# Weights of modulation and projection loaded and split in spans, other preparation moved among the first batch's work

### Which function is being tuned?

```python
mod = (_silu(L0_c) @ L0_wmod).reshape(L0_c.shape[0], 6, 1, -1)
sa, ca, ga, sb, cb, gb = (mod[:, 0], mod[:, 1], mod[:, 2], mod[:, 3], mod[:, 4], mod[:, 5])
ga = (2 * (ga >= 0) - 1) * jnp.maximum(jnp.abs(ga), 0.25)
gb = (2 * (gb >= 0) - 1) * jnp.maximum(jnp.abs(gb), 0.25)
h = _layernorm(x, axis=-1) * (1 + ca) + sa
x = x + ga * _L0_attn_ref(h, L0_attn_Wq, L0_attn_Wk, L0_attn_Wv, L0_attn_Wo)
h = _layernorm(x, axis=-1) * (1 + cb) + sb
x = x + gb * _L0_ffn_ref(h, L0_ffn_gate_w, L0_ffn_w1, L0_ffn_w2, L0_ffn_w3, L0_ffn_sw1, L0_ffn_sw2, L0_ffn_sw3)
```

### Which lines change?

The modulation weight comes in two loads (columns of the first two rows of modulation, then the other four), and `wqkv` in four spans of columns (keys, two halves of the queries, values), each split when it is there. The first two modulation rows are copied, stored and read back by themselves; the other four are copied ahead of the second span's low half, their gates computed after chunks 8 and 10, and they are stored before the swap of chunk 18. The output weight is staged in `xs` from the swap of chunk 8 on and split in four parts among heads 3 to 6 of batch 0, the gate weight at head 7. Each projection waits only for its own span. `x` of batches 2 to 7 is loaded after the output weight's split. In the first norm, two tiles are finished before the next two. GpSimd's first inverse deviation no longer waits for the small loads. After the last batch GpSimd computes the inverse deviation before the low parts of weights 4 and 5 instead of after them, and the last norm's tiles stand one expert tile later on VectorE.

The diff, with little context:

```diff
@@ -183,15 +183,14 @@
         wst = [pr[:, :, :].rearrange("p a b -> p (a b)")[:, 6 * D:6 * D + NPROJ],
-               xs[:, TT:TT + NPROJ // D, :].rearrange("p a b -> p (a b)")]
+               xs[:, 2 * TT:2 * TT + NPROJ // D, :].rearrange("p a b -> p (a b)")]
         spare = rt2[0:HI, :, :].rearrange("p a b -> p (a b)")
-        wo_st = qk_hi[:, 0:16, :].rearrange("p a b -> p (a b)").bitcast(fp32)
+        wo_st = xs[:, 4 * TT:8 * TT, :].rearrange("p a b -> p (a b)")
         wmod_st = qk_lo[:, 0:12, :].rearrange("p a b -> p (a b)").bitcast(fp32)
-        mrow = pr[0:B, :, :].rearrange("p a b -> p (a b)")[:, 0:6 * D]
-        mneg = v_hi[0:B, :, :].rearrange("p a b -> p (a b)").bitcast(fp32)[:, 0:D]
-        mabs = v_lo[0:B, :, :].rearrange("p a b -> p (a b)").bitcast(fp32)[:, 0:D]
-        mneg2 = v_hi[0:B, :, :].rearrange("p a b -> p (a b)").bitcast(fp32)[:, D:2 * D]
-        mabs2 = v_lo[0:B, :, :].rearrange("p a b -> p (a b)").bitcast(fp32)[:, D:2 * D]
+        mrow_a = pr[0:B, :, :].rearrange("p a b -> p (a b)")[:, 0:2 * D]
+        mrow_b = pt_hi[0:B, :, :].rearrange("p a b -> p (a b)").bitcast(fp32)[:, 0:4 * D]
+        msign = pt_lo[0:B, :, :].rearrange("p a b -> p (a b)").bitcast(fp32)
+        mneg, mabs, mneg2, mabs2 = (msign[:, k * D:(k + 1) * D] for k in range(4))
@@ -202,7 +201,9 @@
...
         x0_loaded, x1_loaded, x_loaded = sem("x0_loaded"), sem("x1_loaded"), sem("x_loaded")
-        wqkv_loaded, wo_loaded = sem("wqkv_loaded"), sem("wo_loaded")
+        wmod_loaded = [sem(f"wmod_loaded{k}") for k in range(2)]
+        wqkv_loaded = [sem(f"wqkv_loaded{k}") for k in range(4)]
+        wo_loaded = sem("wo_loaded")
         small_loaded = sem("small_loaded")
@@ -277,8 +278,10 @@
...
         O_BANK, LG_BANK, R_BANK = 3, 7, 6
-        SPANS = ((0, NKV * HD, WSCALE), (NKV * HD, VAT, WSCALE * SCALE), (VAT, NPROJ, WSCALE))
-        NPIECE = 3 * KK + 2
+        QMID = NKV * HD + (VAT - NKV * HD) // 2
+        SPANS = ((0, NKV * HD, WSCALE), (NKV * HD, QMID, WSCALE * SCALE), (QMID, VAT, WSCALE * SCALE), (VAT, NPROJ, WSCALE))
+        WO_PARTS = 4
+        NPIECE = 4 * KK + WO_PARTS + 1
         ROUTE = 8
@@ -383,29 +386,35 @@
...
             sp.dma_start(cT[:, :, :], c_t.rearrange("(k p) b -> p k b", p=128)).then_inc(c_loaded, 16)
-            sp.dma_start(wmod_st.rearrange("p (k n) -> p k n", k=KK),
-                         wmod.rearrange("(k p) n -> p k n", p=128)).then_inc(c_loaded, 16)
+            wm = wmod_st.rearrange("p (k n) -> p k n", k=KK)
+            wmod_k = wmod.rearrange("(k p) n -> p k n", p=128)
+            sp.dma_start(wm[:, :, 0:2 * D], wmod_k[:, :, 0:2 * D]).then_inc(wmod_loaded[0], 16)
             sp.dma_start(xs[:, 0:TT, :], xd[:, 0:TT, :]).then_inc(x0_loaded, 16)
-            for k in range(KK):
-                sp.dma_start(wst[k], wqkv_t[k * 128:(k + 1) * 128, :]).then_inc(wqkv_loaded, 16)
+            def load_span(s):
+                a, b, f = SPANS[s]
+                for k in range(KK):
+                    sp.dma_start(wst[k][:, a:b], wqkv_t[k * 128:(k + 1) * 128, a:b]).then_inc(wqkv_loaded[s], 16)
+            load_span(0)
+            sp.dma_start(wm[:, :, 2 * D:], wmod_k[:, :, 2 * D:]).then_inc(wmod_loaded[1], 16)
+            sp.dma_start(tc[:, :], tabc.rearrange("(a n) -> a n", a=1).to_broadcast([128, tabc.shape[0]])).then_inc(small_loaded, 16)
+            sp.dma_start(tok[:, :], tokc[:, :]).then_inc(small_loaded, 16)
+            def mod_rows(dst, b, a, n, done):
+                sp.dma_start(dst, mscr[bass.ds(b, 1), a * D:(a + n) * D].to_broadcast([128, n * D])).then_inc(done, 16)
+            ra, rb = (t[:, :, :].rearrange("p a b -> p (a b)") for t in (rows_a, rows_b))
+            sp.wait_ge(mod_step, 2)
+            sp.dma_start(mscr[:, 0:2 * D], mrow_a).then_inc(mod_stored, 16)
+            sp.wait_ge(mod_stored, 16)
+            mod_rows(ra, 0, 0, 2, rows_a_loaded)
+            load_span(1)
             sp.dma_start(ropes[:, :, :], rope.rearrange("c p s -> p c s")).then_inc(small_loaded, 16)
             sp.dma_start(gate_f[:, :, :], gate_t.rearrange("(k p) e -> p k e", p=128)).then_inc(small_loaded, 16)
-            sp.dma_start(tc[:, :], tabc.rearrange("(a n) -> a n", a=1).to_broadcast([128, tabc.shape[0]])).then_inc(small_loaded, 16)
-            sp.dma_start(tok[:, :], tokc[:, :]).then_inc(small_loaded, 16)
-            sp.dma_start(wo_st.rearrange("p (h d) -> p h d", h=NH),
-                         wo_t.rearrange("(h p) d -> p h d", p=128)).then_inc(wo_loaded, 16)
-            sp.wait_ge(mod_step, MODSTEPS)
-            sp.dma_start(mscr[:, :], mrow).then_inc(mod_stored, 16)
-            sp.wait_ge(mod_stored, 16)
-            def mod_rows(dst, b, a, n, done):
-                sp.dma_start(dst, mscr[bass.ds(b, 1), a * D:(a + n) * D].to_broadcast([128, n * D])).then_inc(done, 16)
-            ra, rb = (t[:, :, :].rearrange("p a b -> p (a b)") for t in (rows_a, rows_b))
-            mod_rows(ra, 0, 0, 2, rows_a_loaded)
-            mod_rows(rb, 0, 2, 3, rows_b_loaded)
-            sp.wait_ge(weights_lo_set, NPIECE)
+            load_span(2)
+            load_span(3)
             sp.dma_start(xs[:, TT:2 * TT, :], xd[:, TT:2 * TT, :]).then_inc(x1_loaded, 16)
@@ -423,8 +432,18 @@
...
                 for n in range(NKV, NQK):
+                    if b == 0 and n == 8:
+                        sp.wait_ge(weights_lo_set, 4 * KK)
+                        sp.dma_start(wo_st.rearrange("p (h d) -> p h d", h=NH),
+                                     wo_t.rearrange("(h p) d -> p h d", p=128)).then_inc(wo_loaded, 16)
+                    if b == 0 and n == NQK - 2:
+                        sp.wait_ge(mod_step, 16)
+                        sp.dma_start(mscr[:, 2 * D:], mrow_b).then_inc(mod_stored, 16)
+                        sp.wait_ge(mod_stored, 32)
+                        mod_rows(rb, 0, 2, 3, rows_b_loaded)
                     swap_halves(b, n)
                 if b == 0:
+                    sp.wait_ge(weights_lo_set, 4 * KK + WO_PARTS)
                     sp.dma_start(xs[:, 2 * TT:, :], xd[:, 2 * TT:, :]).then_inc(x_loaded, 16)
@@ -631,8 +650,8 @@
...
             pool.wait_ge(consts_set, 12)
+            inverse_std(0)
             pool.wait_ge(small_loaded, 64)
-            inverse_std(0)
             for b in range(B):
@@ -660,9 +679,9 @@
...
             nc.gpsimd.memset(zrow[:, D + 2:W], 0.0).then_inc(zero_rows_set, 1)
+            inverse_std(2 * B - 1)
             down_lo(4)
             down_lo(5)
-            inverse_std(2 * B - 1)
             for n in range(10):
@@ -695,19 +714,27 @@
...
         def _(act):
-            act.wait_ge(c_loaded, 32)
+            act.wait_ge(c_loaded, 16)
             nc.scalar.activation(cE[:, :, :], cT[:, :, :], ACT.Exp, scale=-1.0).then_inc(c_exp, 1)
-            act.wait_ge(wqkv_loaded, 32)
-            for k in range(KK):
-                for a, b, f in SPANS:
-                    nc.scalar.activation(wqkv_hi[:, k, a:b], wst[k][:, a:b], ACT.Copy,
-                                         scale=f).then_inc(weights_hi_set, 1)
-            act.wait_ge(wo_loaded, 16)
-            nc.scalar.activation(wo_hi[:, :, :].rearrange("p a b -> p (a b)"), wo_st, ACT.Copy,
-                                 scale=WSCALE).then_inc(weights_hi_set, 1)
-            act.wait_ge(small_loaded, 64)
-            nc.scalar.activation(gate_hi[:, :, :], gate_f[:, :, :], ACT.Copy, scale=WSCALE).then_inc(weights_hi_set, 1)
+            def span_hi(s):
+                a, b, f = SPANS[s]
+                act.wait_ge(wqkv_loaded[s], 32)
+                for k in range(KK):
+                    nc.scalar.activation(wqkv_hi[:, k, a:b], wst[k][:, a:b], ACT.Copy, scale=f).then_inc(weights_hi_set, 1)
+            def wo_hi_part(q):
+                w = NH // WO_PARTS
+                act.wait_ge(wo_loaded, 16)
+                nc.scalar.activation(wo_hi[:, q * w:(q + 1) * w, :].rearrange("p a b -> p (a b)"),
+                                     wo_st[:, q * w * D:(q + 1) * w * D], ACT.Copy, scale=WSCALE).then_inc(weights_hi_set, 1)
+            def gate_weights_hi():
+                act.wait_ge(small_loaded, 64)
+                nc.scalar.activation(gate_hi[:, :, :], gate_f[:, :, :], ACT.Copy, scale=WSCALE).then_inc(weights_hi_set, 1)
@@ -738,6 +765,8 @@
...
                     act.wait_ge(probs_transposed, (b * NH + h) * PTB + (n + 1))
+                    if b == 0 and h == 0 and n == 0:
+                        act.wait_ge(mod_stored, 32)
                     nc.scalar.activation(pt_hi[:, h % 2, at:at + w], ps[:, bank, 0:w], ACT.Copy,
@@ -792,6 +821,10 @@
...
                         router_exps(b - 1)
+                    if b == 0 and 3 <= h < 3 + WO_PARTS:
+                        wo_hi_part(h - 3)
+                    if b == 0 and h == 3 + WO_PARTS:
+                        gate_weights_hi()
                     if b == B - 1 and h in (9, 11):
@@ -807,8 +840,11 @@
...
+            span_hi(0)
             for m in range(2):
```

(113 more changed lines are left out.)

### Where does the old version spend its time?

The page is one execution under the profiler, slowest core; times in us unless marked ns, Lnnn a source line. Parts: engine busy times, 40 slices in busy tenths (PEclk is TensorE's granted clock), DMA queues, the critical chain, the costliest instruction groups (busy, mean ns, idle before and its releaser), DMA issues. The chain is left out here.

```text
span 1426.1 us, 29465 instructions
## 1 busy us (share of the span) xinstructions
PE 1290.3 (90%) x9791; PEld 905.7 (64%) x9791; DVE 1267.7 (89%) x2885; ACT 808.7 (57%) x2228; POOL 879.9 (62%) x1100
## 2 busy tenths in 40 slices
PE   2779999999999999999999999999998698999980
PEld 0337766766676667667666766676666576688860
DVE  5889889999999999998999999998887579899978
ACT  3249637843883487358537843882497365444430
POOL 0465458657955784787478657955774727655550
PEclk7899999999999999999999999999999899999995
DMA  6450131124103310421141124103302544444429
GB/s 248 103 143 21 27 83 41 34 60 104 32 19 93 86 35 9 114 58 35 31 112 38 35 62 103 40 2 101 79 28 102 158 128 137 111 127 128 126 65 345
DMA packets 78671, 121.32 MB, mean 85 GB/s; under 512 B 11727, under 2 KB 49746, under 8 KB 77404
## 3 DMA queue, kind: packets, MB, share of 16 engines
q1 hardware_dynamic: 66620, 96.18, 24.8%
q0 software_dynamic: 7680, 19.06, 4.0%
q10 hardware_dynamic: 4224, 4.19, 0.8%
HBM read 49.96 MB, written 29.57 MB: 56 GB/s over the span
## 5 line engine op out<-in xcount | busy, mean ns | idle before, releaser
L576 POOL TENSOR_TENSOR pr<-pr,rinv 128x512 f32<-128x512 f32 (+3 forms) x512 | 361.8, 737 | 154.7 <-DVE rinv L1002 154.1
L566 POOL TENSOR_TENSOR rot<-rot,rt 128x512 f32<-128x512 f32 x160 | 209.2, 1312 | 203.8 <-DMA rt<-rot 202.9
L733 ACT ACTIVATE pr<-ps,negm 128x512 f32<-128x512 f32 (+3 forms) x512 | 265.8, 535 | 96.5 <-DVE negm L997 96.0
L997 DVE TENSOR_REDUCE negm<-ps 128x1 f32<-128x512 f32 (+3 forms) x512 | 221.8, 479 | 22.4 <-PE ps L1475 21.6
L719 ACT CAST qk_hi<-rot 128x512 f16<-128x512 f32 x160 | 99.2, 620 | 237.4 <-POOL rot L566 237.3
L1008 DVE SCALAR_TENSOR_TENSOR pt_lo<-ps,pt_hi 128x512 f16<-128x512 f32 (+1 forms) x384 | 215.6, 590 | 4.3 <-ACT pt_hi L741 4.3
L979 DVE TENSOR_TENSOR rot<-ps,ropes 128x1024 f32<-128x1024 f32 x160 | 194.5, 1220 | 23.4 <-PE ps L1392 16.5
L741 ACT ACTIVATE pt_hi<-ps 128x512 f16<-128x512 f32 (+1 forms) x384 | 187.9, 532 | 19.0 <-PE ps L1494 14.8
L1494 PE MATMUL ps<-ident,pr 128*128 128x128 f32 x1280 | 171.2, 277 | 16.4 <-DVE pt_lo L1008 14.4
L1494 PEld LDWEIGHTS ps<-ident,pr 128*128 128x128 f32 x1280 | 139.9, 142 | 32.6 <-DVE pt_lo L1008 16.5
L1390 PE MATMUL ps<-qk_hi 128*128 128x512 f16 (+3 forms) x512 | 153.7, 300 | 6.8 <-ACT pr L733 6.8
(11 more groups left out here) (210 smaller groups left out, 3034.7 us busy)
## 6 DMA issues: line engine op xcount, KB each, us to landing
rt<-rot SPq DMA_DIRECT2D x320, 128.0 KB, 2.3
xt<-expert_in SPq DMA_DIRECT2D x80, 130.0 KB, 2.1
yk<-results SPq DMA_DIRECT2D x16, 512.0 KB, 9.0
stage<-w_t SPq DMA_DIRECT2D x4, 1408.0 KB, 6.3
expert_in<-hm_b SPq DMA_DIRECT2D x8, 512.0 KB, 6.1
xt<-expert_in SPq DMA_DIRECT2D x32, 128.0 KB, 3.1
out<-yk ACTq DMA_DIRECT2D x8, 512.0 KB, 7.0
rows_b<-mod_rows SPq DMA_DIRECT2D x8, 384.0 KB, 4.1
```

The costliest lines, as they stand in the source:

```text
L566: nc.gpsimd.tensor_tensor(rt1[:, r, :], rt1[:, r, :], rt2[:, r, :], ALU.subtract).then_inc(qk_rotated, 1)
L576: last = nc.gpsimd.tensor_tensor(p, p, rinv[:, slot, i:i + 1].to_broadcast([128, w]), ALU.mult)
L733: nc.scalar.activation(pr[:, slot, P_AT[i]:P_AT[i] + w], ps[:, bank, col:col + w], ACT.Exp, bias=negm[:, slot, i:i + 1], accum_out=rsum[:, ...
L997: nc.vector.tensor_reduce(negm[:, slot, i:i + 1], ps[:, bank, col:col + 128 * (i + 1)], AX.X, ALU.max, negate=True).then_inc(max_ready, 1)
```

### How long did it take before?

| what | us |
| --- | --- |
| median of 3 runs (lowest to highest) | 1428.44 (1426.88 to 1429.34) |
| the profiled execution's own time | 1427.75 |
| its span | 1426.1 |
| busy in the span: PE, DVE, ACT, POOL | 1290.3, 1267.7, 808.7, 879.9 |
| mean granted TensorE clock | 0.967 |
| the two last weight parts `w_lo` on POOL (L650), from 1130.05 | 8.06 |

### What did the forecast say?

The prediction took a chain of loads, modulation rows and weight splits to bound the head, then VectorE to pace batch 0's projections. Head 7 us and tail 6 us off 1428.4 gave 1415.4 us, range 1407 to 1422.

### Did it help?

The kernel needs nearly the same time, 0.45% less.

| | before | after |
| --- | --- | --- |
| median of 8 runs each (lowest to highest), us | 1427.26 (1425.22 to 1429.34) | 1420.41 (1418.67 to 1423.25) |
| ratio, 95% interval | | 0.9955 (0.9946 to 0.9964) |
| the profiled execution's own time, us | 1427.75 | 1422.92 |
| its span, us | 1426.1 | 1421.3 |
| busy in the span: DVE, ACT, POOL, us | 1267.7, 808.7, 879.9 | 1271.4, 809.3, 877.1 |

The kernel is 6.85 us faster. The profiled execution of the changed kernel is one of its slower ones, so the two traces show 4.8 us of it.

The account below looks back on a forecast made before the run.

Parts of the forecast that it names:

- The start of the head: Kernel start: modulation copy at about 9.5 us, norm's rows at 16.5, first rotary product at 26, 13 us earlier.
- The price of the moved work: Behind the first rotary product: about 9.5 us of VectorE work moved, not removed, among batch 0's projections and heads.
- the twelve gate instructions: Among batch 0's projections: gate rows moved there cost 3.5 us of VectorE work.
- the 2 MB load of the output weight: Batch 0's projections: this load ahead of the swap of chunk 8 may cost 1 us.
- The prediction's way to a slower kernel: Moved work and 2 MB load stall every following chunk's swap, TensorE's clock falls: 1432 us; chance of slower 0.03.
- The output weight among the heads: Batch 0's heads: the output weight's parts move there, where VectorE was busy 18.80 of 20.00 us; about 1.5 us hidden.
- The forecast of 7 us for the head: Kernel start and batch 0: net gain of 7 us from a 13 us earlier start, less moved work and load.
- The tail: End of attention: inverse deviation first, first expert product near 1133.5 instead of 1140.30 us; gain 6 us.
- later steps would follow their tile: Expert tiles after attention: steps behind the earlier first expert product move up with their tile, so 6 us count.

### Why the prediction got the direction right and the parts of its sum wrong

The main cause: the changed kernel is faster (1420.41 against 1427.26 us, ratio 0.9955) because the first rotary product of batch 0 starts at 25.76 us instead of 39.43, and 4.1 to 4.6 us of these 13.67 are left in the trace from the end of batch 0 on (the traced execution is a slower one of this kernel, 1422.92 us; between the medians it is 6.85 us). Most of the rest pays for VectorE work moved behind that start. With the change's tail part undone (the inverse deviation again behind GpSimd's two weight parts) nearly all of the gain stayed (1421.99 us, ratio 0.9959). With only the split of the modulation weight and its product undone, the first rotary product started at 32.54 us and the gain was gone (ratio 1.0010).

**The start of the head: right.** The prediction put the modulation copy near 9.5 us, the norm's rows at 16.5 and the first rotary product at 26. The trace shows 9.03, 16.35 and 25.76.

**The price of the moved work: its main entries missed.** The prediction took 3.5 us for the twelve gate instructions. They took 8.0 us among the projections (3.04 after chunk 8, 4.95 after chunk 10). VectorE's and GpSimd's timelines of the changed kernel show why for the second six:

```profile
56.70 0.28 DVE L983 TENSOR_SCALAR pt_lo<-pt_hi 8x256 f32<-8x256 f32 x1
56.91 1.38 DVE L984 TENSOR_SCALAR pt_lo<-pt_lo 8x256 f32<-8x256 f32 x1
58.32 1.24 DVE L986 TENSOR_SCALAR pt_lo<-pt_lo 8x256 f32<-8x256 f32 x1
59.60 1.37 DVE L988 TENSOR_TENSOR pt_hi<-pt_lo 8x256 f32<-8x256 f32 x1
```

```profile
56.88 3.82 POOL L585 TENSOR_TENSOR rot<-rot,rt 128x512 f32<-128x512 f32 x3 [7.00 <-DMA rt<-rot]
```

While GpSimd runs its three sums, each of the three gate instructions beside them lasts about as long as one sum (1.27 us) instead of 0.27 to 0.41. A fourth, after chunk 8, took 1.40 us beside a single sum. With the gates put where GpSimd is idle, the same twelve took 3.9 us.

But that placement made the kernel no faster (1424.11 us, ratio 0.9972), because a second entry was mis-sized as well. The prediction charged 1 us for the 2 MB load of the output weight ahead of the swap of chunk 8. In the queue that issues loads that swap stands right behind it:

```profile
45.75 1.64 SPq L437 DMA_DIRECT2D xs<-wo_t  x1
47.99 1.21 SPq L426 DMA_DIRECT2D rt<-rot  x1
```

The swap's sum on GpSimd starts only at 56.88, after a 7.00 us wait. With the gates elsewhere VectorE idled 7.5 us in one piece at that place; with the load moved behind the last swap too, that idle piece went away and the last rotary product came at 84.59 instead of 91.32 us. So in the changed kernel the two costs lie on top of each other: the slow gates fill the hole that the load makes. They are also linked: with only the gates moved GpSimd's sums there still came three in a row (at 63.21 us, after a wait of 8.87), and with the load moved too they came one at a time, so the three sums that slowed the gates are themselves an effect of the load. Moving the gates alone gained nothing; moving the load alone was not run. Moving both gave 1420.74 us (ratio 0.9946, 0.9932 to 0.9960), not told apart from the changed kernel. The prediction's way to a slower kernel, swaps stalled in every chunk and a falling clock of TensorE, did not come about: one swap was held back, and the mean granted clock was 0.968, against 0.967 before.

The last rotary product is then 7.52 us earlier than before: 13.67 less 3.80 of splits and 8.0 of gates, plus the 3.4 us wait for the first chunk that the splits now fill, plus about 1.9 us by which the chunks' low halves and the norm's second step are shorter (13.7 and 3.1 us instead of 14.8 and 4.0). These terms add up to 7.2 us.

**The output weight among the heads: under-counted.** The prediction spoke of 9.5 us of moved work, which beside 3.5 us of splits and 3.5 of gates leaves 2.5 for the output weight, though its low half took VectorE 4.42 us before. In four parts it took 5.9 us, 1.47 each, where VectorE is the limit:

```profile
120.26 1.49 DVE L1002 SCALAR_TENSOR_TENSOR wo_lo<-xs,wo_hi 128x1024 f16<-128x1024 f32 x1
```

A head there takes 5.20 us (the first of them 5.72) instead of 4.58, and from the head before these parts to the one behind the gate weight the lead over the kernel before shrinks from 7.2 to 4.1 us. The prediction had 2.5 us less 1.5 hidden, so 1 us, where 3.1 were lost.

The forecast of 7 us for the head stands beside a measured 5.9 (by the ratio, with the tail part undone; 5.3 by the medians). That it is so near is partly luck: the gates took 4.5 us more than forecast and the load some 6 us more (6.7 at the last rotary product, with the gates out of the way), but the two lay in the same hole and were paid once.

**The tail: the step that failed.** The prediction expected 6 us from computing the inverse deviation ahead of GpSimd's two weight parts. The first expert product did start 11.6 us earlier, at 1128.71, of which 4.6 come from the head, and VectorE's wait went from 4.74 to 0.94 us. So the step that shortens the wait was right. What failed is that later steps would follow their tile: the weight parts, which before ran mostly while VectorE stood idle, now run beside the norm. In the changed kernel, GpSimd and then VectorE:

```profile
1129.95 3.56 POOL L669 TENSOR_TENSOR w_lo<-rt,w_hi 88x1792 f16<-88x1792 f32 x1
1133.48 3.75 POOL L669 TENSOR_TENSOR w_lo<-stage,w_hi 88x1792 f16<-88x1792 f32 x1
```

```profile
1129.99 3.80 DVE L955 SCALAR_TENSOR_TENSOR hm_b<-xn,rstd,rows_b 128x256 f32<-128x256 f32 x1 [0.94 <-POOL rstd L553]
1133.72 0.41 DVE L1390 TENSOR_TENSOR xT_lo<-ps,xT_hi 128x256 f16<-128x256 f32 x1
1134.06 0.32 DVE L1406 SCALAR_TENSOR_TENSOR small<-ps,small 128x176 f32<-128x176 f32 x1
1134.30 3.21 DVE L949 SCALAR_TENSOR_TENSOR xn<-xs,mv,rows_b 128x256 f32<-128x256 f32 x1
```

The norm's instruction with two tiles in SBUF starts at 1129.99 and ends at 1133.79, with the first part; the next of its kind starts at 1134.30 and ends at 1137.5, with the second. Between them, and beside the second part, two VectorE instructions that take one operand from PSUM keep their usual 0.41 and 0.32 us. The Trainium skill, page "SBUF — State Buffer", section "Who interferes with whom", says that a VectorE instruction with two SBUF inputs contends with a GpSimd instruction that reads SBUF, and that one with at most one SBUF input doesn't, outside the two-port modes; the trace agrees (3.80 and 3.21 us against 0.41 and 0.32). The first shared expert's result came 18.8 us after the end of attention, and 19.3 before the change.

The forecast gain was there, behind one more wait. With GpSimd's parts held until the norm was done, the norm's instructions took 0.48 us and the first result came 12.1 us after the end of attention, but the kernel took 1423.29 us, as TensorE waited 5.80 us for a tile whose load was issued behind a weight staging that waits for the first part. With that staging moved behind two more tile loads as well, it took 1414.53 us, ratio 0.9899 (0.9883 to 0.9914), 8 us less than the change by the ratios.

**The sum.** 7 and 6 us were forecast, to 1415; 6.85 in all were measured, to 1420.41, inside the range of 1407 to 1422 but near its end. The head's term was about right in size, partly by luck, and nearly all of the tail's 6 us were missing: undoing the tail part cost 1.6 us by the medians and 0.6 by the ratios, not told apart from nothing.

What stays open: how much the output weight's parts would cost elsewhere among the heads, since no run moved them; what the later load of the output weight alone would give; how the 6.9 us of earlier start that are left without the split of the modulation divide among the spans of the q, k, v weight and the work moved behind them; and whether the new order of loads in the tail would gain anything without the new order on GpSimd.

### What carries over to other kernels?

Before a chain is shortened by letting another engine's work slide behind it, look at what that work will now run beside: here GpSimd work on SBUF took no time from VectorE while VectorE was idle, and stretched VectorE's instructions with two SBUF inputs to its own end when they met (0.48 us to 3.80). When two costs fall into the same hole, removing one can show nothing, as moving the slow gates did here, so follow an experiment that gains nothing by its waits list to the next wait, and take that away too. A large load also costs what the next small transfer in its queue is late, here some 7 us; consider its place behind the last transfer of the ring.

### What did the runs show of the hardware?

- Twelve VectorE instructions on 8 partitions and 256 columns took 3.9 us with GpSimd idle and 8.0 us where four of them met its sums on 128x512 operands. Even the form with one tensor input (`TENSOR_SCALAR`, 0.27 us alone) took 1.24 to 1.40 us there.
- A swap (two transfers of 128 KB) issued behind a 2 MB load in the same queue was ready for its user about 8.9 us after its first issue (47.99 to 56.88); the median of these transfers from issue to landing is 2.3 us. The 2 MB load itself, issued at 45.75, took 10.4 us to land.
- 3.80 and 3.21 us for 0.48 us instructions ended each time within 0.3 us of the end of the GpSimd instruction beside them.
